# Mixture-of-experts layer in a two-layer network: first product turned and fed with one weight load per tile, two indirect DMAs in flight, routing of later batches placed by hand

## The chip, the cores and the metric

One core of one Trainium2 chip runs the whole network in one launch. The metric is the device time in microseconds (us) of that launch. The engines are PE (TensorE, matmuls; PEld is its weight load), DVE (VectorE), ACT (ScalarE), POOL (GpSimd) and SP (SyncE, which here issues all plain DMAs; POOL issues the indirect ones). Each engine runs its own queue in order, and they meet at semaphores.

## What is computed

The input is four sequences (batches 0 to 3) of 512 tokens with 128 features. Four blocks follow one another, each `x = x + block(layernorm(x))`:

```python
x = x + attn0(ln(x))                     # 16 heads of 8, causal
x = x + moe(ln(x))
x = x + attn1(ln(x))                     # rotary, one key and value head
x = x + fp4_ffn(ln(x))                   # both operands quantised to FP4 blocks

def moe(x):
    # 8 experts, the 2 nearest centroids of a token by hyperbolic distance
    xh = project(x @ Wp + bp)
    w, i = softmax(top2(-arccosh(1 + 2 * diff_sq / denom)))
    h = gelu(x @ W1[e] + b1[e])          # 128 -> 512, exact gelu
    return sum(w * (h @ W2[e] + b2[e]))  # 512 -> 128, the token's two experts alone
```

## The kernel before

**One order for all engines.** `network_order` (L235) makes a single list of steps; each engine walks through it and issues its own part of every step. A step's name, such as ("M", "H", 3), stands for the product H of expert tile 3. So moving a step in the list moves its instructions on every engine's queue, SP's and POOL's included. `merged` interleaves two lists evenly; `with_round` hangs steps of other work behind an expert round.

**Attention.** `attention_order` (L91) makes one list per batch and layer: the scores S (PE) with their maxima (DVE, L828), the turned scores ST (PE) with their exponentials (ACT, L715), the values PV, the output turned (OT, ONT) and multiplied (WO). While layer 1's scores alternate with experts' tiles, the first 12 score units (`ALONE`) use one pair of PSUM banks, so each waits for the maxima of the one before.

**Routing.** For each batch b the steps are LN, NORM, XT (turn), XH (times Wp), SQ, DOT, R0 to R4 (distances, two nearest, shares), CNT and RANK (how many tokens of an expert stand ahead), and POS (`place_vector`, L1331): each token's slot in its expert's tiles. DVE does most of it in short linked operations; POOL does the powers (L1152, L1465, L1468) and the square. The second batch of a half also makes the table of the tiles' experts (`tid_i`, `hot`), and the semaphore `pos` is raised after all of it.

**Tiles.** Batches 0 and 1 are one half, 2 and 3 the other. A half has 23 tiles of 128 token slots, each for one expert, so 46 in all. SCAT (L1479, eight indirect DMAs a batch, POOL) writes normed rows to `pairs_scratch`; FILL (L911, SP) has zeroed it. GATH (L1491) fetches results, and COMB (L1326, DVE) adds them to x with the shares.

**A tile's round** (`experts_order`, L160; the PE part is `experts_tensor`, L1175): SP loads the tile's rows (XG, L1168, four buffers, issued four rounds ahead). REG (L1210) loads the expert's offset into a register of PE. XTT (L1217) turns the rows; DVE splits them into `x_hi` and `x_lo` (L1317, L1318), both float32r. H (L1230 to L1233) is three float32r products of 512 columns and one with a one-hot row for b1, out of all experts' weights, which lie in SBUF as `w_hi` and `w_lo`. ACT applies Gelu (L1275) to 512 columns. HT (L1239) turns the result in four transposes, ACT copies them (L1280), and Y (L1251) makes the second product in four fp32 matmuls and one row for b2 (L1253). ACT copies the output (L1285, one PSUM bank), and SP stores it (L1171, three buffers). The round with k in `experts_order` holds XTT of tile k+2, H of k+1, HT of k and Y of k-1; it is number k+2 of the list, and rounds are numbered by the list below.

**Weights.** At the start SP copies W1 within DRAM to `w1_scratch` (L1685), loads it in eight pieces of 256 KB during batch 1's attention (LOADE, L917), and ACT (L1092) and POOL (L1097) split it (WS) in the attention of batches 2 and 3. LOADX (L926) loads the second weights of the last two experts, whose place the scattered rows use first; LOADF (L930 to L932) loads the FP4 weights.

**Around the change.** Batch 1's routing stands in layer 0's last stage (batch 3's turned scores), with the scatters of batches 0 and 1. Batches 2 and 3 are routed in rounds 0 to 13 of the experts. Layer 1's first products for batch 0 hang on rounds 32 to 38, and its first scores are merged with the rounds from 40 on. Gathers of batches 2 and 3 follow the experts in two blocks of eight.

Of the kernel before, what the change touches and what calls it, by code (L numbers as in the profile page):

```python
# [38 lines left out]
P = 128  # L39
# [14 lines left out]
XG, YB = 4, 3  # L54
# [173 lines left out]

def merged(one, two):
# [5 lines left out]
def network_order():  # L235
# [23 lines left out]
    weights = [("SETUP", "WS", e, 0, 0) for e in range(E)]  # L259
# [4 lines left out]
    o += merged(merged(rest[1:] + last, route[0]), merged(weights, zeros[NTL:]))  # L264
    o += merged(rest3, route[1][:3] + scatter[0][:2])
    late = 5 * len(steps0[B]) // 8
    o += merged(of("A0", steps0[B][:late]), merged(route[1][3:], scatter[0][2:]))
    o += merged(of("A0", steps0[B][late:]) + of("A0", steps0[B + 1]), route[2][:2] + scatter[1]) + setup("LOADX", "LOADF")
# [10 lines left out]
    for r, names in enumerate((("XT",), ("XH", "SQ"), ("DOT",), ("R0",), ("R1", "RA", "RB"), ("R2", "R3"), ("R4",), ("CNT", "RANK"), ("POS",))):  # L279
        put(r, *((n, 2, 0, 0) for n in names))  # L280
    for r, names in ((0, ("LN",)), (1, ("NORM",)), (3, ("XT",)), (4, ("XH", "SQ")), (6, ("DOT",)), (7, ("R0",)), (9, ("R1", "RA", "RB")),
                     (10, ("R2", "R3")), (11, ("R4", "CNT")), (12, ("RANK",)), (13, ("POS",))):
        put(r, *((n, 3, 0, 0) for n in names))
    for m in range(2 * NB):
        put(9 + m * 5 // 8, pairs("SCAT", 2, m, 9 + m * 5 // 8))
        put(14 + m * 3 // 4, pairs("SCAT", 3, m, 14 + m * 3 // 4))
    for m, step in enumerate(quant):
        with_round[16 + 2 * m] += step
    at = NTL + 3
    for m in range(2 * NB):  # L290
        put(at + m // 2, pairs("GATH", 0, m, at + m // 2))
        put(at + 4 + m * 3 // 4, pairs("GATH", 1, m, at + 4 + m * 3 // 4))
    put(at + 5, *(("COMB", 0, t, 0) for t in range(NB)))
    for r, names in enumerate((("LN", "NORM"), ("XT", "Q"), ("QS", "QH"), ("K", "QM"), ("KS", "SPLITQ"), ("KH", "LOADA"), ("KM", "V"))):
        with_round[at + 6 + r] += of("A1", [step for n in names for step in first1 if step[:2] == (n, 0)])
    for t, r in enumerate((10, 11, 11, 12)):
        put(at + r, ("COMB", 1, t, 0))
    for r, n in ((12, "LN"), (13, "NORM")):
        with_round[at + r] += of("A1", [(n, 1, 0, 0)])
    o += flat(rounds[r] + with_round[r] for r in range(at + 14))  # L300
# [4 lines left out]
    o += merged(flat(rounds[at + 14:]), of("A1", s0[:early]))  # L305
    o += of("A1", s0[early:early + 2]) + gather[2] + of("A1", s0[early + 2:])
# [5 lines left out]
    o += gather[3]  # L312
    for step in steps1[1]:
# [9 lines left out]
def network(nc, z, wqkv, wout, cent, wp, bp, w1, b1, w2, b2, wq, bq, wk, bk, wv, bv, wo, bo,  # L323
            wg, wu, wd, rope_q, rope_k, pick, out):
    ctx = ExitStack()
    with ctx:
# [64 lines left out]
        w_hi = sb("w_hi", [P, E, F], F32R)  # L391
        w_lo = sb("w_lo", [P, E, F], F32R)
# [13 lines left out]
        x_hi = sb("x_hi", [P, 2, P], F32R)  # L406
        x_lo = sb("x_lo", [P, 2, P], F32R)
# [26 lines left out]
        h_sb = pT0[:, 0:2 * F].rearrange("p (s c) -> p s c", s=2)  # L434
# [27 lines left out]
        w1i = nc.dram_tensor("w1_scratch", [E, P, F], F32).ap()  # L462
# [102 lines left out]
        def attention_tensor(pe, take, layer, name, b, g, u):  # L565
# [29 lines left out]
            elif name == "ST":  # L595
# [5 lines left out]
                if n == 0 and layer:  # L601
                    for read in ("hT", "yb", "xsplit"):
# [298 lines left out]
        def setup_sync(sp, name, c):  # L901
# [11 lines left out]
            elif name == "LOADE":  # L913

                if c == 0:
                    sp.wait_ge(ld_b, 16 * 5)
                sp.dma_start(w_lo[:, c, :].bitcast(F32), w1i[c]).then_inc(ld_we, 16)  # L917
                if c < E - 2:
                    sp.dma_start(w2_sb[:, c], w2[c].rearrange("(c p) n -> p c n", p=P)).then_inc(ld_we, 16)
            elif name == "LOADX":  # L920

                sp.wait_ge(ld_e, 32)
                sp.wait_ge(scat, 16 * 2 * TH)
# [70 lines left out]
        def setup_vector(dve, name, c):  # L994
# [15 lines left out]
            elif name == "BROWS":  # L1010
                dve.wait_ge(ld_b, 16 * 5)
# [75 lines left out]
        def setup_scalar(act, name, c):  # L1087
            if name == "WS":

                if c == 0:  # L1090
                    act.wait_ge(ld_we, 16 * (2 * E - 2))
                act.activation(w_hi[:, c, :], w_lo[:, c, :].bitcast(F32), ACT.Copy).then_inc(M["wupper"], 1)  # L1092

        def setup_gpsimd(pool, name, c):
            if name == "WS":
                pool.wait_ge(M["wupper"], c + 1)
# [717 lines left out]
```

## Time and profile before

| | us |
|---|---|
| median of three runs | 695.59 (694.75 to 698.32) |
| the profiled execution | 692.14 |
| its span, first to last instruction | 690.4 |
| share of the span, PE / DVE / ACT / POOL busy | 83 / 68 / 49 / 32% |
| layer 0's attention, to the first expert product | 0 to 257.4 |
| the 46 expert tiles, with routing and layer 1's first steps | 257.4 to 420.4 |
| layer 1's attention and the FP4 block | 420.4 to 690.4 |

The profile is of one execution. Durations below are its own, and its 692.14 us, not the median, is the time that a sum over them is made against. A busy PE can still be waiting inside, because matmuls overlap: the start of one to the start of the next is what it costs. Idle time of an engine that others don't wait for costs nothing.

### The profile page before, as it was taken

How to read it: one execution, taken by the hardware profiler on the slowest of the kernel's cores; microseconds unless marked ns; L12 is line 12 of the kernel's file. 1: busy time of each engine (PE TensorE's matmuls, PEld its weight loads, DVE VectorE, ACT ScalarE, POOL GpSimd, SP SyncE). 2: the span in 40 equal slices, each digit the busy share in tenths (PEclk: the TensorE clock that was granted, in tenths of full speed). 3: DMA queues.
4: the chain of work that ended last, by engine and by line, in shares of the span. 5: the costliest groups of instructions: out<-in, count | busy, mean ns of one | idle time of the engine just before them, and what ended most of it. 6: DMA issues, size and time to landing. Idle time of an engine off the chain costs nothing.

```text
span 690.4 us, 12847 instructions
## 1 busy us (share of the span) xinstructions
PE 576.3 (83%) x4451; PEld 391.4 (57%) x4502; DVE 466.8 (68%) x1155; ACT 338.6 (49%) x654; POOL 222.2 (32%) x224
## 2 busy tenths in 40 slices
PE   3586999999888869979988799488988999887775
PEld 1343566566555348868966566244655666445544
DVE  4689787858883625765555566947876878565981
ACT  2021767667666545435535132346656666765221
POOL 6411010222234332361454025612021102234784
PEclk9999999999999989999999899979999999999987
DMA  8527786855412131122224014203103110000001
GB/s 258 139 51 182 170 238 138 165 146 105 89 38 60 40 108 29 54 74 66 78 70 115 10 31 120 65 25 92 28 25 96 38 37 27 14 14 1 15 17 30
DMA packets 51294, 53.43 MB, mean 77 GB/s; under 512 B 6975, under 2 KB 44081, under 8 KB 51201
## 3 DMA queue, kind: packets, MB, share of 16 engines
q1 hardware_dynamic: 49185, 48.42, 27.4%
q0 software_dynamic: 2048, 4.20, 2.2%
q8 instruction: 38, 0.62, 0.4%
q14 instruction: 23, 0.19, 0.1%
HBM read 33.56 MB, written 21.10 MB: 79 GB/s over the span
## 4 chain that ended last, share of the span: by engine, by line
PE 38%; DVE 15%; POOL 4%; issue 4%; ACT 3%; DMA 1%; SPq 1%; POOLq 0%; DVEq 0%; ACTq 0%
PE ps L632 5%; PE ps L1251 5%; DVE mx L828 4%; PE ps L589 4%; PE ps L613 4%; PE ps L1239 2%; PE ps L1535 2%; PE ps L658 2%; PE ps L592 2%; PE ps L616 1%; ACT pT L715 1%; PE ps L1230 1%; DVE xn L1145 1%; PE ps L1232 1%; PE ps L1231 1%
## 5 line engine op out<-in xcount | busy, mean ns | idle before, releaser
L828 DVE TENSOR_REDUCE mx<-ps 128x2 f32<-128x1024 f32 (+2 forms) x192 | 196.0, 1040 | 67.0 <-PE ps L592 65.9
L715 ACT ACTIVATE pT<-ps 128x512 f32<-128x512 f32 x320 | 182.8, 596 | 54.1 <-PE ps L616 50.5
L592 PE MATMUL ps<-mask_qk,identb 128*128 128x128 bf16 (+2 forms) x352 | 87.8, 250 | 3.5 <-DVE mx L828 1.6
L616 PE MATMUL ps<-mask_kq,identb 128*128 128x128 bf16 (+1 forms) x320 | 81.6, 255 | 4.5 <-issue 2.6
L632 PE MATMUL ps<-pT,vA 128*32 128x512 f32 (+3 forms) x1024 | 79.5, 446 | 1.4 <-ACT pT L715 1.4
L613 PE MATMUL ps<-stB,kA 128*128 128x384 bf16 (+3 forms) x241 | 56.2, 301 | 11.1 <-ACT pT L715 10.7
L589 PE MATMUL ps<-stA 128*128 128x384 bf16 (+3 forms) x247 | 56.5, 309 | 6.7 <-DVE mx L828 3.3
L589 PE MATMUL ps<-kA,stA 128*128 128x384 bf16 (+3 forms) x245 | 54.6, 304 | 8.6 <-DVE mx L828 8.4
L613 PE MATMUL ps<-stB 128*128 128x384 bf16 (+3 forms) x240 | 55.7, 300 | 5.6 <-ACT pT L715 4.4
L632 PEld LDWEIGHTS ps<-pT,vA 128*32 128x32 f32 x1024 | 40.9, 112 | 32.9 <-issue 21.8
L1275 ACT ACTIVATE pT<-ps 128x512 f32<-128x512 f32 x46 | 27.4, 595 | 61.0 <-PE ps L1233 60.9
L1251 PE MATMUL ps<-w_sb,pT 128*128 x368 | 49.9, 279 | 0.8 <-ACT pT L1285 0.8
L1251 PEld LDWEIGHTS ps<-w_sb,pT 128*128 128x128 f32 x368 | 45.8, 195 | 1.9 <-issue 1.8
L756 ACT ACTIVATE oT<-ps 128x512 f32<-128x512 f32 x32 | 19.1, 597 | 51.4 <-PE ps L632 51.4
L613 PEld LDWEIGHTS ps<-stB,kA 128*128 128x128 bf16 x256 | 21.5, 99 | 37.3 <-ACT pT L715 25.2
L589 PEld LDWEIGHTS ps<-stA 128*128 128x128 bf16 x256 | 24.3, 101 | 28.3 <-issue 12.0
L589 PEld LDWEIGHTS ps<-kA,stA 128*128 128x128 bf16 x256 | 23.7, 100 | 26.8 <-DVE mx L828 10.2
L616 PEld LDWEIGHTS ps<-mask_kq,identb 128*128 128x128 bf16 x320 | 31.8, 99 | 11.1 <-issue 1.4
L613 PEld LDWEIGHTS ps<-stB 128*128 128x128 bf16 x256 | 22.2, 99 | 27.7 <-ACT pT L715 15.0
L592 PEld LDWEIGHTS ps<-mask_qk,identb 128*128 128x128 bf16 x352 | 35.4, 101 | 2.4 <-issue 0.6
L722 ACT ACTIVATE mrow<-ps 12x512 bf16<-12x512 f32 x32 | 18.6, 580 | 28.4 <-PE ps L640 28.2
L869 POOL TENSOR_TENSOR part<-q,part 128x512 bf16<-128x512 f32 x8 | 9.2, 1164 | 60.6 <-ACT part L746 60.6
(300 smaller groups left out, 1136.0 us busy)
## 6 DMA issues: line engine op xcount, KB each, us to landing
stA<-stack_scratch SPq DMA_DIRECT2D x48, 192.0 KB, 3.3
stB<-stack_scratch SPq DMA_DIRECT2D x48, 192.0 KB, 4.2
stack_scratch<-part SPq DMA_DIRECT2D x12, 384.0 KB, 3.2
stack_scratch<-part SPq DMA_DIRECT2D x12, 256.0 KB, 3.1
pairs_scratch<-b1r SPq DMA_DIRECT2D x46, 64.0 KB
pT<-pairs_scratch SPq DMA_DIRECT2D x46, 64.0 KB, 2.0
outs_scratch<-pT SPq DMA_DIRECT2D x46, 64.0 KB
w_lo<-w_scratch SPq DMA_DIRECT2D x8, 256.0 KB, 3.6
```

Source lines behind the costliest of these rows:

```text
L589: pe.matmul(ps[:, bank, at:at + w], stA[:, 0, h, qb * P:w], kk[:, 0:w], start=(at == 0), stop=False)
L592: last = pe.matmul(diagonal, identb[:], mask_qk[:].unsqueeze(1).broadcast_to([P, per, P]), start=False, stop=True)
L613: last = pe.matmul(bank[:, at:at + w], kk[:, kb * P:(kb + 1) * P], stB[:, 0, h, kb * P:T], start=(at == 0), stop=False)
L616: last = pe.matmul(blocks, identb[:], mask_kq[:].unsqueeze(1).broadcast_to(blocks.shape), start=False, stop=True)
L632: last = pe.matmul(ps[VW * j:VW * (j + 1), O_BANK, kb * P:T], vA[:, kb, g * HG + j if layer == 0 else 0, :], pT[:, g % 2, j, off:off + w], ...
L658: pe.matmul(misc[0:m, :], w[:], xnT[:], start=True, stop=True).then_inc(a[name.lower()], 1)
L715: act.activation(dst_, src, ACT.Exp, scale=SCALE).then_inc(a["ex"], 1)
L722: act.activation(mrow[32 * (g % 2):32 * (g % 2) + 3 * HG, :], misc[0:3 * HG, :], ACT.Copy).then_inc(a["negm"], 1)
L756: act.activation(oT[:], ps[:, O_BANK, :], ACT.Copy).then_inc(a["oTs"], 1)
L828: nc.vector.tensor_reduce(mx[:, g % 2, qb, heads[0]:heads[0] + nh], src, AX.X, ALU.max).then_inc(a["maxd"], 1)
L1251: pe.matmul(o, hT[:, n % 2, c * P:(c + 1) * P], w2e[:, bass.ds(tiles[n] + c * D, D)], start=(c == 0), stop=False)
L1275: act.activation(h_sb[:, n % 2, :], ps[:, S_BANK[1] + n % 2, :], ACT.Gelu).then_inc(M["ge"], 1)
```

## The change

**The product is turned.** H takes a tile's weights as the stationary operand and the turned rows as the moving one, in fp32, so its result has features on partitions and HT goes away. The bias b1 then belongs to partitions: a step BIAS makes it for all tiles of a half (`b1T`), and four Gelus of 128 columns add it. DVE copies the turned rows (one copy, no split). Four turned buffers and two PSUM banks let XTT run a round further ahead.

**Each tile's weights are loaded.** The step W on SP reads the tile's offset into a register and loads 256 KB of W1 into one of five buffers. The DRAM copy, the eight loads and the split are gone.

**Two indirect DMAs in flight.** SCAT and GATH each have one semaphore for each of a token's two experts, and wait for the one before of that kind to land. COMB waits for its own rows alone.

**The order.** POS raises `pos` behind the positions and once more behind the tile table. Batch 1's routing and the scatters are placed by hand in layer 0's last stage (`placed`), batch 2's routing up to RB with them. The first row tiles, weights and BIAS come ahead of layer 0's last values (PV); the first transposes and the first product come between its last steps. The rest of routing, the scatters, gathers, sums and layer 1's first steps get new rounds; layer 1's first scores are merged with the last four rounds; the last two blocks of gathers are merged into layer 1's steps. LOADF moves into round 4.

```diff
-XG, YB = 4, 3
+XG, YB, XT_, WR = 4, 3, 4, 5
...
-    for k in range(-2, last + 1):
+    for k in range(-2, last):
         o = []
         if k == -2:
             o += [("XG", n, 0, 0) for n in range(XG)]
+            o += [("W", n, 0, 0) for n in range(WR - 1)]
+        elif k + WR < last:
+            o.append(("W", k + WR, 0, 0))
         if k + 2 < last:
-            o += [("REG", k + 2, 0, 0), ("XTT", k + 2, 0, 0)]
+            o.append(("REG", k + 2, 0, 0))
+        o += [("XTT", n, 0, 0) for n in range(last) if k == max(n - 2 - (2 <= n % NTL), -2)]
         if 0 <= k + 1 < last:
             o.append(("H", k + 1, 0, 0))
-        if 0 <= k < last:
-            o.append(("HT", k, 0, 0))
-        if k >= 1:
-            o.append(("Y", k - 1, 0, 0))
+        if k >= 0:
+            o.append(("Y", k, 0, 0))
...
+    blocks = {0: routing(1, "XH", "SQ"), 2: scatter[0][2:3], 5: routing(1, "DOT", "R0"), 7: scatter[0][3:4], 8: routing(1, "R1", "RA", "RB"),
+              10: scatter[0][4:5], 12: routing(1, "R2", "R3"), 14: scatter[0][5:6], 17: scatter[0][6:], 18: routing(1, "R4", "CNT"),
+              output + 1: routing(1, "RANK", "POS"), value[1]: scatter[1][:2] + routing(2, "LN", "NORM"), value[1] + 3: scatter[1][2:5],
+              value[2] - 2: routing(2, "XT"), value[2] + 1: scatter[1][5:7] + routing(2, "XH", "SQ"), value[2] + 4: scatter[1][7:],
+              value[2] + 6: routing(2, "DOT", "R0"), value[2] + 8: routing(2, "R1", "RA", "RB")}
+    o += placed(of("A0", main), blocks)
     rounds = [of("M", r) for r in experts_order()]
+    sent = rounds[0][:XG + WR - 1] + of("M", [("BIAS", 1, 0, 0)])
+
+    pv, ot, ont, wo = of("A0", steps0[B + 1])
+    o += sent + setup("LOADX") + [pv, ot] + rounds[0][XG + WR - 1:] + [ont] + routing(2, "R2", "R3") + rounds[1] + [wo]
...
+    for r, b, names in ((2, 3, ("LN",)), (2, 2, ("R4", "CNT")), (3, 3, ("NORM",)), (3, 2, ("RANK",)), (4, 3, ("XT",)), (4, 2, ("POS",)),
+                        (5, 3, ("XH", "SQ")), (6, 3, ("DOT", "R0")), (7, 3, ("R1", "RA", "RB")), (8, 3, ("R2", "R3")), (10, 3, ("R4", "CNT")),
+                        (11, 3, ("RANK",)), (12, 3, ("POS",))):
+        put(r, *((n, b, 0, 0) for n in names))
+    with_round[4] += setup("LOADF")
     for m in range(2 * NB):
-        put(9 + m * 5 // 8, pairs("SCAT", 2, m, 9 + m * 5 // 8))
-        put(14 + m * 3 // 4, pairs("SCAT", 3, m, 14 + m * 3 // 4))
+        put(6 + m, pairs("SCAT", 2, m, 1))
+        put(14 + m // 2, pairs("SCAT", 3, m, 1))
+    put(20, ("BIAS", 3, 0, 0))
...
-    o += merged(flat(rounds[at + 14:]), of("A1", s0[:early]))
-    o += of("A1", s0[early:early + 2]) + gather[2] + of("A1", s0[early + 2:])
+    o += merged(flat(rounds[at + 19:]), of("A1", s0[:early]))
+    o += of("A1", s0[early:early + 2]) + merged(of("A1", s0[early + 2:]), gather[2])
...
             elif name == "LOADE":
-
-                if c == 0:
-                    sp.wait_ge(ld_b, 16 * 5)
-                sp.dma_start(w_lo[:, c, :].bitcast(F32), w1i[c]).then_inc(ld_we, 16)
...
+            elif name == "W":
+
+                hf, k = n // NTL, n % NTL
+                if k == 0:
+                    sp.wait_ge(M["pos"], tabled(hf))
+                if n >= WR:
+                    sp.wait_ge(M["h"], n - WR + 1)
+                at = sp.value_load(tid_i[0:1, hf, k:k + 1], min_val=0, max_val=(E - 1) * F)
+                quarters = w1.rearrange("e d (q r) -> (e d q) r", q=FC)
+                sp.dma_start(wr[:, n % WR, :], quarters[bass.ds(at, F), :].rearrange("(d q) r -> d (q r)", q=FC)).then_inc(ld_h[n % WR], 16)
...
+            elif name == "BIAS":
+
+                hf = b // 2
+                pe.wait_ge(M["pos"], tabled(hf))
+                take(M["b1T"], hf + 1)
+                for c in range(FC):
+                    last = pe.matmul(misc[:, c * NTL:(c + 1) * NTL], b1r[:, c * P:(c + 1) * P].bitcast(F32), hot[:, hf, :].bitcast(F32),
+                                     start=True, stop=True)
+                last.then_inc(M["bias"], 1)
...
             elif name == "H":
...
-                pe.matmul(bank, x_hi[:, n % 2, :], whi, start=True, stop=False)
-                pe.matmul(bank, x_hi[:, n % 2, :], wlo, start=False, stop=False)
-                pe.matmul(bank, x_lo[:, n % 2, :], whi, start=False, stop=False)
-                pe.matmul(bank, hot[:, hf, k:k + 1].broadcast_to([P, P]), b1r[:], start=False, stop=True).then_inc(M["h"], 1)
-            elif name == "HT":
-                pe.wait_ge(M["ge"], n + 1)
-                if n:
-                    pe.wait_ge(M["hT"], n)
+                pe.wait_ge(ld_h[n % WR], 16 * (n // WR + 1))
                 for c in range(FC):
-                    last = pe.transpose(ps[:, ST_BANK[0], c * P:(c + 1) * P], h_sb[:, n % 2, c * P:(c + 1) * P], ident[:])
-                last.then_inc(M["ht"], 1)
+                    last = pe.matmul(ps[:, S_BANK[1] + n % 2, c * P:(c + 1) * P], wr[:, n % WR, c * P:(c + 1) * P],
+                                     x_t[:, n % XT_, :], start=True, stop=True)
+                last.then_inc(M["h"], 1)
...
-                act.activation(h_sb[:, n % 2, :], ps[:, S_BANK[1] + n % 2, :], ACT.Gelu).then_inc(M["ge"], 1)
...
+                for c in range(FC):
+                    ins = act.activation(hT[:, n % 2, c * P:(c + 1) * P], ps[:, S_BANK[1] + n % 2, c * P:(c + 1) * P], ACT.Gelu,
+                                         bias=b1T[:, hf, c, k:k + 1])
+                ins.then_inc(M["ge"], 1)
...
-                link(v, v.tensor_copy(x_hi[:, n % 2, :], turned))
-                v.tensor_tensor(x_lo[:, n % 2, :], turned, x_hi[:, n % 2, :].bitcast(F32),
-                                ALU.subtract).then_inc(M["xsplit"], 1)
+                v.tensor_copy(x_t[:, n % XT_, :], turned(n)).then_inc(M["xT"], 1)
...
-            ins = v.tensor_copy(pos_i[:, b], pos[:])
+            v.tensor_copy(pos_i[:, b], pos[:]).then_inc(M["pos"], 1)
...
-                    g_.indirect_dma_start(xs_d[hf], at, xe[hf][:, row, :], None).then_inc(scat, 16)
+                    if b or t:
+                        pool.wait_ge(scat[k], 16 * (b * NB + t))
+                    g_.indirect_dma_start(xs_d[hf], at, xe[hf][:, row, :], None).then_inc(scat[k], 16)
...
-                    g_.indirect_dma_start(yg[hf][k][:, row, :], None, ys_d[hf], at).then_inc(ld_yg[b % 2], 16)
+                    if b or t:
+                        pool.wait_ge(ld_yg[k], 16 * (b * NB + t))
+                    g_.indirect_dma_start(yg[hf][k][:, row, :], None, ys_d[hf], at).then_inc(ld_yg[k], 16)
```

## Rows read from the trace of the kernel before

**Rows 1.** The page, busy time of each engine, its share of the span, instructions.
```profile
PE 576.3 (83%) x4451; PEld 391.4 (57%) x4502; DVE 466.8 (68%) x1155; ACT 338.6 (49%) x654; POOL 222.2 (32%) x224
```
**Rows 2.** Windows: stretch, length, five engines' busy time (instructions), PEclk, DMA share, GB/s.
```profile
70.00:140.00 70.00, 65.65 (x601) 42.87 (x610) 53.84 (x102) 48.87 (x90) 9.04 (x10) 0.99 0.79 185
...
200.00:257.40 57.40, 46.02 (x384) 26.24 (x389) 26.62 (x109) 32.98 (x60) 21.76 (x23) 0.92 0.23 64
257.40:303.00 45.60, 40.46 (x280) 35.09 (x280) 31.23 (x155) 21.68 (x44) 16.57 (x16) 0.98 0.18 52
303.00:350.50 47.50, 47.37 (x333) 42.67 (x333) 25.69 (x76) 24.59 (x54) 19.43 (x20) 0.96 0.26 75
350.50:380.00 29.50, 24.25 (x150) 18.68 (x150) 16.44 (x51) 12.13 (x27) 12.69 (x13) 1.00 0.32 88
380.00:420.40 40.40, 34.00 (x212) 25.51 (x215) 22.09 (x42) 13.60 (x30) 8.36 (x8) 0.92 0.09 25
```
**Rows 3.** Timeline of PE, one tile's round: start, us, engine, line, operation, operands, count.
```profile
312.19 0.30 PE L1217 MATMUL ps<-ident,pT 128*128 128x128 f32 x1
312.24 0.47 PE L1230 MATMUL ps<-w_hi,x_hi 128*128 x1
...
313.69 1.06 PE L1251 MATMUL ps<-w_sb,pT 128*128 x8
...
314.64 0.30 PE L1217 MATMUL ps<-ident,pT 128*128 128x128 f32 x1
```
**Rows 4.** Timelines of DVE, POOL, SP and PE where layer 0's attention ends.
```profile
233.11 0.17 DVE L1380 CAST pos_i<-pos 128x8 int32<-128x8 f32 x1
...
236.94 1.04 POOL L1152 TENSOR_TENSOR rstd<-veps,half 128x4 f32<-128x4 f32 x1
238.18 1.09 POOL L1479 DMA_INDIRECT pairs_scratch<-w_sb,pos_i  x1 [0.20 <-issue]
...
247.14 0.96 POOL L1479 DMA_INDIRECT pairs_scratch<-w_sb,pos_i  x1 [0.30 <-issue]
...
252.98 4.91 SPq L1168 DMA_DIRECT2D pT<-pairs_scratch  x6
...
257.43 0.79 PE L1230 MATMUL ps<-w_hi,x_hi 128*128 x1
```
**Rows 5.** Lines of PE, 257.4 to 420.4: group, count, busy us, mean ns, idle.
```profile
L1192 PE MATMUL ps<-cpT,q 128*128 128x8 f32 x16 | 2.9, 255 | 0.4 <-POOL q L1462 0.4
```
**Rows 6.** ACT by line: count, ns min/median/max, first and last start, shape.
```profile
L1270 ACT ACTIVATE q<-ps,cols x4: 687/687/689, 143.7 to 270.4; 128x512 f32<-128x512 f32 x4
...
L1263 ACT ACTIVATE q<-ps x4: 597/598/605, 138.4 to 267.1; 128x512 f32<-128x512 f32 x4
...
L1285 ACT ACTIVATE pT<-ps x46: 253/277/281, 266.6 to 420.4; 128x128 f32<-128x128 f32 x46
```
**Rows 7.** The same of SP's issues and PE's register load; the landing is L917's.
```profile
L1168 SPq DMA_DIRECT2D pT<-pairs_scratch x46: 320/432/1852, 253.0 to 396.4; - x46
...
L1171 SPq DMA_DIRECT2D outs_scratch<-pT x46: 319/320/425, 266.9 to 420.7; - x46
...
L917 SPq DMA_DIRECT2D w_lo<-w_scratch x8: 343/390/747, 70.1 to 103.0; - x8
...
DMA to landing us min/median/max: 2.7/3.6/5.3
...
L1210 PEldq TENSOR_LOAD <-tid_i x46: 296/310/572, 252.3 to 406.2; - x46
```
**Rows 8.** Landing of L1479's indirect DMAs; then ten fills in the timeline of SP.
```profile
DMA to landing us min/median/max: 2.2/2.3/4.3
...
112.44 7.22 SPq L911 DMA_DIRECT2D pairs_scratch<-b1r  x10
```
**Rows 9.** Waits, 380 to 420.4: who waited for whom, us in total, times, longest.
```profile
DVE mx L828 <- PE ps L592: 11.6, 11, 2.3
```
**Rows 10.** Timeline of DVE: the first sum over batch 2's gathered rows.
```profile
437.40 0.34 DVE L1326 SCALAR_TENSOR_TENSOR x<-vraw,share,x 128x128 f32<-128x128 f32 x1
```

More of the change, by code:

```diff
@@ L226, in fp4_order, with placed @@
     return o + rest(m) + [("DA", n // pairs, n % pairs, 0) for n in (m - 1, m)]
+def placed(main, blocks):
+    o = []
+    for i, step in enumerate(main):
+        o += blocks.get(i, []) + [step]
+    return o
 def merged(one, two):
@@ L263, in network_order, with routing @@
     last, rest3 = upto(of("A0", steps0[3]), ("A0", "S", 3, 3, 0))
-    o += merged(merged(rest[1:] + last, route[0]), merged(weights, zeros[NTL:]))
+    o += merged(merged(rest[1:] + last, route[0]), zeros[NTL:])
+    def routing(b, *names):
+        return of("M", [(n, b, 0, 0) for n in names])
     o += merged(rest3, route[1][:3] + scatter[0][:2])
-    late = 5 * len(steps0[B]) // 8
-    o += merged(of("A0", steps0[B][:late]), merged(route[1][3:], scatter[0][2:]))
-    o += merged(of("A0", steps0[B][late:]) + of("A0", steps0[B + 1]), route[2][:2] + scatter[1]) + setup("LOADX", "LOADF")
+    main = steps0[B]
+    value, output = [main.index(("PV", B - 1, g, 0)) for g in range(3)], main.index(("WO", B - 2, 0, 0))
+    blocks = {0: routing(1, "XH", "SQ"), 2: scatter[0][2:3], 5: routing(1, "DOT", "R0"), 7: scatter[0][3:4], 8: routing(1, "R1", "RA", "RB"),
[4 more added lines that the diff above has]
+    o += placed(of("A0", main), blocks)
     rounds = [of("M", r) for r in experts_order()]
+    sent = rounds[0][:XG + WR - 1] + of("M", [("BIAS", 1, 0, 0)])
+    pv, ot, ont, wo = of("A0", steps0[B + 1])
+    o += sent + setup("LOADX") + [pv, ot] + rounds[0][XG + WR - 1:] + [ont] + routing(2, "R2", "R3") + rounds[1] + [wo]
     quant = [[("SETUP", n, c, 0, 0)] for c in range(3) for n in ("QW", "QV", "TW")]
@@ L293, in network_order @@
[L293 to L296, printed above, removed]
+        put(at, pairs("GATH", 0, m, at))
+        put(at + 7, pairs("GATH", 1, m, at + 7))
+    for t, r in enumerate((4, 6, 7, 9)):
+        put(at + r, ("COMB", 0, t, 0))
@@ L297, in network_order @@
+    for r, names in enumerate((("LN",), ("NORM",), ("XT",), ("Q",), ("QS", "QH"), ("K", "QM"), ("KS", "SPLITQ"), ("KH", "LOADA"), ("KM", "V"))):
+        with_round[at + 9 + r] += of("A1", [step for n in names for step in first1 if step[:2] == (n, 0)])
+    for t, r in enumerate((14, 15, 16, 17)):
         put(at + r, ("COMB", 1, t, 0))
-    for r, n in ((12, "LN"), (13, "NORM")):
+    for r, n in ((17, "LN"), (18, "NORM")):
         with_round[at + r] += of("A1", [(n, 1, 0, 0)])
-    o += flat(rounds[r] + with_round[r] for r in range(at + 14))
+    o += flat(rounds[r] + with_round[r] for r in range(2, at + 19))
@@ L601, in attention_tensor @@
                 if n == 0 and layer:
-                    for read in ("hT", "yb", "xsplit"):
+                    for read in ("yb", "xT"):
                         pe.wait_ge(M[read], HALVES * NTL)
@@ L922, in setup_sync @@
                 sp.wait_ge(ld_e, 32)
-                sp.wait_ge(scat, 16 * 2 * TH)
+                for k in range(2):
+                    sp.wait_ge(scat[k], 16 * TH)
                 sp.wait_ge(N["xt"], B + 2)
@@ L1162, in experts_sync @@
                 if n % NTL == 0:
-                    sp.wait_ge(scat, 16 * 2 * TH * (hf + 1))
+                    for c in range(2):
+                        sp.wait_ge(scat[c], 16 * TH * (hf + 1))
                 if n == 0:
@@ L1726, in _ @@
                     attention_scalar(act, int(stage[1]), *step)
-                elif stage == "SETUP":
-                    setup_scalar(act, *step[:2])
                 elif stage == "M":
```

104 lines of the change are left out of this document (43 added, 61 removed).

## The prediction

> **What bounds the kernel now.** I read the page first. PE is busy for 83% of the span and no other engine for more than 68% [rows 1], so what the change takes off PE counts wherever PE is the one that others wait for. Then the windows, cut where the work changes. The experts run from 257.4 to 420.4 us, 163.0 us for 46 tiles, with 146.1 us of PE busy and 16.9 idle [rows 2]. In the second of their four windows (303 to 350.5, B below; A, C and D are the others) PE is busy for 47.37 of 47.50 us: nothing but its own instructions sets the pace, and DVE, ACT and DMA are half idle or more. In A and C routing and layer 1's first products stand between the tiles, and PE waits for 5.1 and 5.3 us. In D the scores of layer 1 alternate with DVE's maxima: DVE waits 11.6 us for PE, in 11 waits [rows 9], and PE idles for 6.4. Before the experts, from 200 to 257.4, PE idles for 11.4 us. The timeline of PE then gives a tile's round in B: 312.19 to 314.64, that is 2.45 us [rows 3].
>
> **The tile on PE.** A round's split product (four matmuls of 512 columns) and the four transposes behind it stand from 312.24 to 313.69: 1.45 us, all removed [rows 3]. Added are four fp32 matmuls of 128 by 128, each two instructions. The second product has the same eight and one row for b2, and takes 313.69 to 314.64, 0.95 us. Eight ninths are 0.84; with the b2 row counted as nothing it is 0.95; I take 0.89. The round becomes 2.45 - 1.45 + 0.89 = 1.89 us, 0.56 less; for 46 tiles **-25.8 us**.
>
> **The tile on ACT.** Gelu of 512 columns and a copy of 512 go; four Gelus of 128 with a bias from SBUF come. A 128-column ACTIVATE takes 277 ns; a bias vector adds 687 - 598 = 89 ns [rows 6]; so 4 x 0.366 = 1.46 us, with the output's copy 1.74. That is under 1.89, but the copy frees the one bank that the next second product writes, and it queues behind the Gelus on ACT: up to 0.15 us a round can show, and any ACT work of layer 1 in C shows sooner than now.
>
> **The tile on SP.** Today SP issues a row tile (432 ns) and an output store (320 ns). The weights add a register load, seen on PE's queue as 310 ns (572 at most), and an issue of 256 KB like L917's, 390 ns [rows 7]: 1.45 us together. The bound check and address arithmetic that come with the register are not shown for SP. Below they cost nothing; above I let the weight issue cost what POOL's issue with computed addresses does, (247.14 - 238.18) / 7 = 1.28 us [rows 4], and the load its 572 ns: 2.6 us. I take 1.9, nearer the plain issues, because the DMA has one address and not 128: level with PE's round. The SP queue is in order, so the wait for a free weight slot holds row tiles and stores behind it; that slot was freed a round earlier. A load lands 3.6 us after its issue (5.3 at most) [rows 7] and is issued some four rounds, 7.6 us, ahead.
>
> The Trainium skill (DMA: Bandwidth & Descriptors, section "Latency and other measured facts") states a floor of about 600 ns for a `tensor_load`. PE's loads here, at a median of 310, do not agree with it. By it SP's round would be 2.2 us; B's 19 rounds would take 41.8 instead of 38.9, and the forecast would be 674.
>
> **DMA.** A tile moves 384 KB instead of 128. At the 185 GB/s that the chip held from 70 to 140 us [rows 2] that is 2.1 us; B's rounds cannot be much under 2.0 on average. Before the experts a DRAM copy of 2 MB, its 2 MB reload and the hi/lo split on ACT and POOL vanish. PE was 94% busy from 70 to 140, so I take nothing there (bounds -3 to +1).
>
> **The start.** Batch 1's positions are ready at 233.28, but the scatter starts at 238.18, behind the tile table on DVE and behind batch 2's power on POOL (236.94 to 237.98) [rows 4]. The change signals right behind the positions and puts two scatters ahead of that power: 4.8 us sooner. The limit of two in flight costs nothing: two issues take 2.56 us and one lands in 2.3 [rows 4, 8]; where one lands late, routing's squares and powers queue behind it on POOL, and DVE's next routing step waits for those. Batch 2's power and square now stand between the scatters: +2.4. The last one lands at 247.14 - 4.8 + 2.4 + 2.3 = 247.0 instead of 249.4. The seven setup loads that SP issued ahead of the row tiles move behind the first weights (LOADX) and into round 4 (LOADF), so row tiles start at 247.0 instead of 252.98. The first weights follow four row tiles: 247.0 + 1.7 + 0.7 + 3.6 = 253.0, when the first product can start (257.43 now): **-4.4 us**, between -8 and 0. Late next are LOADX's second-product weights, issued behind four weight loads: 247.0 + 1.7 + 4 x 0.7 + 0.8 + 3.6 = 256, about when the first second product comes.
>
> **Order of work.** Batch 2's routing moves into layer 0's tail. Its PE part (half of L1192's 2.9 us [rows 5], as much for the norms beside them) is 3 us: **-3.0** in A; the 11.4 idle us before 257.4 cover it, and without that cover it would return there. The turned bias costs **+0.5** in the experts. A tile's copy out of PSUM on DVE is one operation instead of two.
>
> **Idle time of PE.** It was 16.9 us. Shorter tiles hide less: routing on DVE in A must fit into rounds of 1.9, ACT and SP have some 0.1 us of slack in B, and in D only four rounds stand between twelve score units that use one pair of banks. I take 25, **+8.1**; bounds 10 and 45 us (the second if D's 6.4 and A's 5.1 triple and B loses 10).
>
> By window: A 38.8, B 38.9 (2.04 a round), C 26, D 39.2, together 142.8 instead of 163.0. Behind the experts eight gathers of batch 2 take some 12 us with the landing of the last and are first needed 17 us after 420.4 [rows 10]: nothing, with +3 as the bound if they land late.
>
> **Sum.** -4.4 - 25.8 - 3.0 + 0.5 + 8.1 = -24.6 us. The profiled execution took 692.14 us and would take 667.5; the median of the runs, 695.59, is 3.45 above it, so I forecast **671 us** (658 to 684 by itself).
>
> **Rivals.**
> SP paces the experts: its round is 2.6 us. B becomes 19 x 2.6 = 49.4, 10.5 more; A, C and D are already above 2.6 a round. 681 us. For it: the unseen arithmetic; against: SP's plain issues take a third of a round. Chance 0.18.
> The idle time shrinks, since no DVE-linked split is left between transpose and product and a tile is turned two rounds ahead: 10 us instead of 25. 656 us. Chance 0.15.
> The start gains nothing: scatters land in 4.3 us, the longest seen [rows 8], so each of four pairs takes 2 us more, or routing in the tail holds up PE. 676 to 679 us. Chance 0.06.
> Slower: the weight traffic paces the tiles. SP's ten fills of 64 KB took 7.22 us [rows 8], so 384 KB at that rate take 4.3 us; 41 rounds are then 176 us instead of the 104 of A, B and C, and the kernel takes 744 us. It ends up slower from a round of (104 + 24.6) / 41 = 3.1 us, 125 GB/s. Against it: the 185 GB/s above, with smaller pieces. Chance 0.11.
> The change does not do what it says: weights arrive late or in A routing sets every round as now, and gains and waits cancel. 693 to 698 us. Chance 0.04.
>
> **Numbers.** The forecast has 0.46. The range of 653 to 690 leaves out the slow rival, the one of no change and a part of the fast one, 0.2 together; its ends are the bounds of the idle time (10 and 45 us) about the sum. A measurement of this kernel tells about 0.5% from no change: faster by more has 0.46 + 0.18 + 0.15 + 0.06 = 0.85, within it 0.04, slower 0.11.
>
> **What would show it.** Right: transposes of row tiles 1.9 to 2.1 us apart where nothing else runs; the first product near 253; biased ACTIVATEs of 128 columns near 366 ns; the last second product near 396; PE idle of about 25 us in the stage. Wrong: the first product waiting for its weights round after round (DMA rival), SP issues without gaps and rounds of 2.3 or more (SP rival), or PE waiting for ACT's output copy.

## The result, and the profile after

The changed kernel takes 686.64 us (median of 10 runs, 684.30 to 688.52); the kernel before, beside it on the same chip, 695.31 (10 runs, 689.94 to 700.90). The ratio is 0.9877, 95% interval 0.9844 to 0.9910: faster by 8.7 us, where 24.6 were forecast. The profiled execution took 686.38 us, with a span of 684.7 against 690.4 before: 5.7 us less, to which the account below is made.

The page first (engines as in [rows 1]), then windows (columns as in [rows 2]). They are cut at events of this kernel: the first product at 252.93, tile 22's row transpose, the last tile ahead of the long gap of PE, the last second product ahead of layer 1's scores, the last second product.

```profile
PE 557.6 (81%) x4467; PEld 382.3 (56%) x4518; DVE 450.2 (66%) x1111; ACT 333.4 (49%) x738; POOL 211.7 (31%) x216
```
```profile
200.00:252.90 52.90, 43.29 (x358) 24.18 (x360) 24.65 (x118) 29.32 (x53) 21.52 (x22) 0.94 0.26 74
252.90:302.40 49.50, 46.49 (x403) 44.72 (x402) 30.64 (x141) 28.59 (x103) 20.27 (x20) 1.00 0.66 182
302.40:339.40 37.00, 31.97 (x276) 30.84 (x276) 17.08 (x55) 19.35 (x75) 11.69 (x12) 1.00 0.66 178
339.40:376.00 36.60, 24.66 (x164) 21.04 (x164) 9.44 (x24) 13.00 (x46) 14.08 (x14) 0.81 0.40 112
376.00:414.30 38.30, 24.88 (x130) 16.06 (x133) 22.10 (x42) 7.77 (x24) 7.25 (x7) 0.78 0.15 37
...
252.90:414.30 161.40, 128.00 (x971) 112.66 (x974) 79.25 (x260) 68.72 (x244) 53.29 (x53) 0.90 0.48 131
```

PE's busy time fell by 18.7 us (576.3 to 557.6), yet the span lost only 5.7: the rest became idle time. In the experts PE was busy for 146.1 of 163.0 us [rows 2] and is now busy for 128.00 of 161.40, so 33.4 us are idle instead of 16.9. It is not spread evenly: from 252.9 to 302.4 PE idles for 3.0 us, from 339.4 to 376.0 for 11.9 of 36.6. The waits of PE from 252.9 to 414.3 (who waited for whom: us in total, times, longest) name it:

```profile
PE ps L670 <- DVE xn L1154: 11.7, 1, 11.7
PE ps L612 <- DVE mx L851: 6.1, 4, 2.1
PE ps L1252 <- DMA pT<-pairs_scratch: 4.8, 4, 2.8
PE ps L615 <- DMA stA<-stack_scratch: 4.5, 1, 4.5
```

One wait of 11.7 us: L670 turns layer 1's first normalized rows and needs DVE's L1154. DVE in turn waited for POOL, whose timeline shows what stood in its queue (start, us, then the instruction; in brackets the idle time before it and its releaser; the last line is DVE's):

```profile
318.68 1.01 POOL L1524 DMA_INDIRECT vraw<-outs_scratch,pos_i  x1 [13.21 <-DMA outs_scratch<-pT]
319.99 1.09 POOL L1524 DMA_INDIRECT on_all<-outs_scratch,pos_i  x1 [0.31 <-issue]
323.26 1.06 POOL L1524 DMA_INDIRECT vraw<-outs_scratch,pos_i  x1 [2.18 <-DMA vraw<-outs_scratch,pos_i]
324.63 0.94 POOL L1524 DMA_INDIRECT on_all<-outs_scratch,pos_i  x1 [0.30 <-PE ps L1252]
...
349.77 0.94 POOL L1524 DMA_INDIRECT on_all<-outs_scratch,pos_i  x1 [0.90 <-DMA on_all<-outs_scratch,pos_i]
350.75 0.25 POOL L1160 TENSOR_SCALAR veps<-mv 128x4 f32<-128x4 f32 x1
351.08 1.04 POOL L1161 TENSOR_TENSOR rstd<-veps,half 128x4 f32<-128x4 f32 x1
...
352.16 1.14 DVE L1154 SCALAR_TENSOR_TENSOR xn<-x,mv,rstd 128x128 f32<-128x128 f32 x4 [12.96 <-POOL rstd L1161]
```

Sixteen gathers of batches 0 and 1 take from 318.68 to 350.7. Gathers of one kind (first or second choice) come 4.2 us apart in the mean, because each waits for the landing of the one before it; the LayerNorm power L1161 stands behind all of them. Its input from DVE was there at 339. A gather's step also waits for a row transpose on PE (L1252), and the profile names that at some of them; but the last one asked for, tile 31's, starts at 325.99, so the later gathers wait for landings. PE then shows the stop and what follows it:

```profile
341.35 0.31 PE L1278 MATMUL ps<-b2r,hot 128*128 128x128 f32 x1
353.36 1.11 PE L670 MATMUL ps<-ident,xn 128*128 128x128 f32 x4 [11.70 <-DVE xn L1154]
...
354.48 1.92 PE L1263 MATMUL ps<-x_t,wr 128*128 128x128 f32 x8
...
359.67 1.06 PE L1263 MATMUL ps<-x_t,wr 128*128 128x128 f32 x8
```
```profile
330.00:341.60 11.60, 11.30 (x99) 1.00 0.76 213
341.60:345.00 3.40, 0.06 (x1) 1.00 0.71 182
345.00:349.00 4.00, 0.00 (x0) 0.58 0.41 117
349.00:353.30 4.30, 0.00 (x0) 0.50 0.12 31
353.30:355.00 1.70, 1.65 (x8) 0.50 0.00 0
355.00:357.00 2.00, 2.00 (x11) 0.50 0.00 0
357.00:359.00 2.00, 2.00 (x9) 0.50 0.00 0
359.00:362.00 3.00, 3.00 (x22) 0.95 0.42 103
```

The second fence has PE alone: length, busy, granted clock, DMA. After the stop the same eight matmuls take 1.92 us at a granted clock of 0.50 (1.2 GHz) and 1.06 once it is 1.00 again (2.4 GHz).

Where nothing stands between tiles, PE's timeline answers to [rows 3]. The fences behind it each have one line of the kernel as in [rows 6, 7]: the Gelu, SP's register load, and the weight loads with their landing.

```profile
292.93 0.30 PE L1252 MATMUL ps<-ident,pT 128*128 128x128 f32 x1
293.07 1.12 PE L1263 MATMUL ps<-x_t,wr 128*128 128x128 f32 x8
294.02 1.06 PE L1276 MATMUL ps<-w_sb,pT 128*128 x8
294.83 0.31 PE L1278 MATMUL ps<-b2r,hot 128*128 128x128 f32 x1
294.98 0.30 PE L1252 MATMUL ps<-ident,pT 128*128 128x128 f32 x1
```
```profile
L1307 ACT ACTIVATE pT<-ps,b1T x184: 349/367/378, 254.3 to 408.5; 128x128 f32<-128x128 f32 x184
```
```profile
L1190 SPq TENSOR_LOAD <-tid_i x46: 262/300/882, 244.7 to 376.3; - x46
```
```profile
L1192 SPq DMA_DIRECT2D wr<-in_L_ffn_W_dram x46: 338/348/372, 245.7 to 377.0; - x46
...
DMA to landing us min/median/max: 2.5/2.9/4.6
```

A round is 1.98 to 2.05 us of PE without a gap, a biased Gelu 367 ns, a weight load lands 2.9 us after its issue, and the register load in front of it takes 300 ns.

### The profile page after: what moved, and what is told of

It is laid out like the page before. It is cut to its first block, busy times and chain, and to the rows that moved or that the text cites. A ratio compares the mean times of both kernels' runs of the same rounds, so it can differ in the third digit from the quotient of the medians.

```text
span 684.7 us, 13051 instructions
## 1 busy us (share of the span) xinstructions
PE 557.6 (81%) x4467; PEld 382.3 (56%) x4518; DVE 450.2 (66%) x1111; ACT 333.4 (49%) x738; POOL 211.7 (31%) x216
## 4 chain that ended last, share of the span: by engine, by line
PE 28%; DVE 10%; DMA 6%; POOL 4%; issue 4%; ACT 4%; SPq 0%; POOLq 0%; DVEq 0%; ACTq 0%
PE ps L655 5%; PE ps L636 4%; PE ps L612 3%; DVE mx L851 3%; PE ps L1263 2%; PE ps L1568 2%; PE ps L681 2%; PE ps L1276 2%; DMA pT<-pairs_scratch 2%; DMA w_sb<-outs_scratch,pos_i 1%; DMA on_all<-outs_scratch,pos_i 1%; PE ps L639 1%; ACT pT L738 1%; PE ps L615 1%; DVE xn L1154 1%
## 5 line engine op out<-in xcount | busy, mean ns | idle before, releaser
L738 ACT ACTIVATE pT<-ps 128x512 f32<-128x512 f32 x320 | 183.0, 596 | 57.1 <-PE ps L639 53.7
L1307 ACT ACTIVATE pT<-ps,b1T 128x128 f32<-128x128 f32 x184 | 52.4, 368 | 54.4 <-PE ps L1263 54.4
L636 PE MATMUL ps<-stB,kA 128*128 128x384 bf16 (+3 forms) x241 | 56.1, 301 | 11.1 <-ACT pT L738 10.8
L612 PE MATMUL ps<-kA,stA 128*128 128x384 bf16 (+3 forms) x245 | 56.2, 310 | 9.8 <-DVE mx L851 9.5
L612 PE MATMUL ps<-stA 128*128 128x384 bf16 (+3 forms) x247 | 55.1, 303 | 6.8 <-DVE mx L851 3.7
L1263 PE MATMUL ps<-x_t,wr 128*128 128x128 f32 x368 | 52.2, 287 | 0.0
L1263 PEld LDWEIGHTS ps<-x_t,wr 128*128 128x128 f32 x368 | 47.7, 202 | 1.6 <-issue 1.1
L612 PEld LDWEIGHTS ps<-stA 128*128 128x128 bf16 x256 | 24.0, 99 | 27.7 <-issue 10.6
```

The costliest lines, as they stand in the source:

```text
L612: pe.matmul(ps[:, bank, at:at + w], stA[:, 0, h, qb * P:w], kk[:, 0:w], start=(at == 0), stop=False)
L636: last = pe.matmul(bank[:, at:at + w], kk[:, kb * P:(kb + 1) * P], stB[:, 0, h, kb * P:T], start=(at == 0), stop=False)
L738: act.activation(dst_, src, ACT.Exp, scale=SCALE).then_inc(a["ex"], 1)
L1263: last = pe.matmul(ps[:, S_BANK[1] + n % 2, c * P:(c + 1) * P], wr[:, n % WR, c * P:(c + 1) * P], x_t[:, n % XT_, :], start=True, stop=True)
L1307: ins = act.activation(hT[:, n % 2, c * P:(c + 1) * P], ps[:, S_BANK[1] + n % 2, c * P:(c + 1) * P], ACT.Gelu, bias=b1T[:, hf, c, k:k + 1])
```

## The experiments

Each ratio is to the kernel before on the same chip, with its 95% interval. As the mark for them the changed kernel ran once more, unedited.

> The changed kernel as it is, on the same chip as the runs beside it, as the mark for them: ratio 0.984 to 0.991 as before. If the scatters' limit costs 3 us by itself, this lies 0.4% above the kernel with free scatters (0.9883); if not, at the same ratio.

684.24 us, ratio 0.9870 (0.9837 to 0.9902), as in the first comparison.

**No limit on the gathers.**

```diff
-                    if b or t:
-                        pool.wait_ge(ld_yg[k], 16 * (b * NB + t))
-                    g_.indirect_dma_start(yg[hf][k][:, row, :], None, ys_d[hf], at).then_inc(ld_yg[k], 16)
+                    g_.indirect_dma_start(yg[hf][k][:, row, :], None, ys_d[hf], at).then_inc(ld_yg[b % 2], 16)
-                for k in range(2):
-                    dve.wait_ge(ld_yg[k], 16 * (b * NB + e + 1))
+                if e == 0:
+                    dve.wait_ge(ld_yg[b % 2], 16 * 2 * NB * (b // 2 + 1))
-    for t, r in enumerate((4, 6, 7, 9)):
+    for t, r in enumerate((8, 8, 9, 9)):
```

> The changed kernel with the limit of two in flight taken from the gathers alone; batch 0's four sums stand in rounds 33 and 34, behind the landing of the whole batch. Theory (the limit makes each gather of a batch wait 2 to 4 us for the landing of one before it, and layer 1's first LayerNorm power stands behind them in POOL's queue): 16 gathers take about 16 x 1.3 = 21 us instead of 32, the power comes near 340 instead of 351, PE's idle stretch of 11.7 us before 353.4 shrinks to under 3 us, and the kernel takes 674 to 680 us. Rival (the loss belongs to stage D, where only four tile rounds stand between twelve score units and their maxima): the power comes earlier all the same, but D gets longer by as much, and the time stays within 683 to 688 us.

674.07 us, ratio 0.9736 (0.9699 to 0.9773). The gathers come 1.25 us apart, from 320.4 to 339.2, the power starts at 341.5, and PE has no stop above 1.2 us between 312 and 364. The last gather and the power:

```profile
339.22 0.94 POOL L1522 DMA_INDIRECT on_all<-outs_scratch,pos_i  x1 [0.30 <-issue]
...
341.47 1.04 POOL L1161 TENSOR_TENSOR rstd<-veps,half 128x4 f32<-128x4 f32 x1
```

The rival had expected the next stage to get longer by what was won; it does not.

**No limit on the scatters.**

```diff
-                    if b or t:
-                        pool.wait_ge(scat[k], 16 * (b * NB + t))
```

> The changed kernel with the limit taken from the scatters alone. Theory: the last scatter of batch 3 is issued near 297 instead of 304.5, the 6.9 us between the transposes of tiles 22 and 23 become 2 to 3, the first gather starts some 5 us sooner, and the kernel takes 680 to 683 us. Rival (the half boundary is held by something else, the tile table or the stores): within 684 to 688 us. Second rival (free scatters meet the weight traffic and the row tiles of the first half land late): no gain, and more than 2.2 us between transposes from 275 to 300.

684.20 us, ratio 0.9883 (0.9841 to 0.9925). The last scatter is issued at 296.34 instead of 304.51 and the gathers start at 315.7; the profiled span is 3.0 us shorter, but the ratio is that of the changed kernel. The forecast saving does not show in the times: 684.2 us lies in the rival's range. The 6.9 us between the transposes of tiles 22 and 23 became 5.2, not 2 to 3.

**No limit on either** (both edits above).

> The changed kernel without the limit on scatters and gathers. Theory: both gains add up, since the boundary sets when the gathers start: 667 to 676 us, with PE's idle time from 253 to the last second product under 35 us. Rival (stage D paces): 680 us or more, with the chain of scores and maxima as long as it is now.

670.07 us, ratio 0.9697 (0.9660 to 0.9734), in the theory's range; the interval overlaps that of free gathers alone (0.9699 to 0.9773). Its windows, cut at the same events as the last three above, and the sum:

```profile
304.90:340.20 35.30, 31.97 (x277) 30.93 (x277) 16.70 (x54) 19.49 (x75) 16.38 (x18) 1.00 0.74 189
340.20:362.90 22.70, 21.84 (x164) 18.43 (x164) 9.50 (x24) 12.90 (x46) 7.61 (x7) 1.00 0.60 171
362.90:401.30 38.40, 24.66 (x129) 15.69 (x133) 22.05 (x42) 7.73 (x23) 7.26 (x7) 0.78 0.14 35
...
254.20:401.30 147.10, 125.24 (x971) 109.80 (x974) 79.53 (x260) 68.78 (x244) 53.75 (x53) 0.94 0.53 144
```

The same 164 instructions of PE that took 36.6 us in the changed kernel take 22.7: 11.1 us less idle and 2.8 less busy, the second since the clock is 1.00 and not 0.81. The window of the scores takes 38.4 us against 38.3. So the limit's cost lies ahead of the scores, not in them. From the first product to the last second product it is 147.1 us instead of 161.4, with 21.9 us idle.

**The limit alone, added to the kernel before**, in its order of work, with the sums still waiting for a whole batch.

```diff
-        scat = sem("scat")
+        scat = [sem(f"scat{k}") for k in range(2)]
+                    if b or t:
+                        pool.wait_ge(scat[k], 16 * (b * NB + t))
...
+                    if b or t:
+                        pool.wait_ge(ld_yg[k], 16 * (b * NB + t))
-                    dve.wait_ge(ld_yg[b % 2], 16 * 2 * NB * (b // 2 + 1))
+                    for k in range(2):
+                        dve.wait_ge(ld_yg[k], 16 * NB * (b + 1))
```

> The kernel before with nothing but the limit of two in flight on scatters and gathers added. Theory: there a round is 2.45 us and the gathers of one batch are spread over four rounds, so a landing of 2.3 to 3 us costs less: 0 to 5 us slower than before. Rival (the limit costs nothing anywhere, as the prediction had it): within 2 us of before.

702.23 us, ratio 1.0152 (1.0128 to 1.0176): slower by 10.6 us, twice the upper end of the theory and far from the rival. The landing of the gathers from 330 to 375, and two of one kind:

```profile
DMA to landing us min/median/max: 2.5/2.6/2.7
```
```profile
340.37 0.95 POOL L1499 DMA_INDIRECT vraw<-outs_scratch,pos_i  x1 [1.10 <-PE ps L1219]
341.63 1.23 POOL L1499 DMA_INDIRECT on_all<-outs_scratch,pos_i  x1 [0.30 <-issue]
343.65 0.95 POOL L1499 DMA_INDIRECT vraw<-outs_scratch,pos_i  x1 [0.79 <-DMA vraw<-outs_scratch,pos_i]
```

Even without weight traffic a pair takes 3.28 us, not the 2.56 of its two issues: 2.6 to land and some 0.7 until the next issue begins. In this profile the experts end 4.4 us later and the span behind them is 3.7 us longer; the last gather is issued at 453.7 and not at 441.5.

**Order only, limit kept.** Batch 1's gathers go behind the power, its sums one round later.

```diff
-        put(at + 7, pairs("GATH", 1, m, at + 7))
+        put(at + 10 + m // 2, pairs("GATH", 1, m, at + 10 + m // 2))
-    for t, r in enumerate((14, 15, 16, 17)):
+    for t, r in enumerate((15, 16, 17, 18)):
-    for r, n in ((17, "LN"), (18, "NORM")):
+    for r, n in ((18, "LN"), (18, "NORM")):
```

> The changed kernel with the limit kept and batch 1's gathers moved behind layer 1's first LayerNorm power in POOL's queue, two per round from round 35 (its sums one round later). Theory (the loss is the limit times the place in POOL's queue): the power comes near 338 instead of 351, the 11.7 us stretch of PE shrinks to under 3 us, and the kernel takes 0.965 to 0.978 of before, near what free gathers gave. Rival (a limited gather holds whatever stands behind it: now POOL's additions for layer 1's keys and queries wait in its place): the first stretch goes, but another of 5 us or more opens between 345 and 375, and the ratio stays at 0.98 to 0.99.

680.23 us, ratio 0.9827 (0.9799 to 0.9856). The power starts at 342.0 and the old stop is gone, but the rival is right about what comes next. POOL, ACT and PE of this kernel:

```profile
356.07 0.94 POOL L1524 DMA_INDIRECT on_all<-outs_scratch,pos_i  x1 [0.38 <-issue]
357.04 1.27 POOL L898 TENSOR_TENSOR q<-q 128x512 f32<-128x512 f32 x1
358.34 0.63 ACT L765 ACTIVATE part<-q 128x512 bf16<-128x512 f32 x1 [7.81 <-POOL q L898]
358.87 1.12 ACT L1307 ACTIVATE pT<-ps,b1T 128x128 f32<-128x128 f32 x4
...
360.40 1.85 PE L1276 MATMUL ps<-w_sb,pT 128*128 x7 [5.25 <-ACT pT L1314]
```

POOL's addition L898 for layer 1 now stands behind the last limited gather; ACT waits 7.81 us for it with a tile's Gelu behind that wait, and PE waits 5.25 us for the Gelu (the named releaser, the copy L1314 of the tile before, had ended at 350.5). The ratio lies in the rival's range: by the medians, moving the gathers won a third of what freeing them did (0.987 to 0.983, against 0.974), though its interval overlaps that of the changed kernel (0.9837 to 0.9902).

**Weights for five tiles only, limit kept.** Tiles from the sixth on load nothing and use the five weights in the ring.

```diff
                 if n >= WR:
-                    sp.wait_ge(M["h"], n - WR + 1)
+                    return
-                pe.wait_ge(ld_h[n % WR], 16 * (n // WR + 1))
+                pe.wait_ge(ld_h[n % WR], 16)
```

> The changed kernel, limit kept, in which only the first five tiles load weights and all later ones use these five (so the first product of the other tiles takes other tiles' weights); 10.5 MB of traffic and the register work on SP are left out. Theory (part of what a limited gather waits for is the weight traffic: pairs of gathers came 4.1 us apart in the changed kernel, 3.3 in the kernel before with the limit added): pairs come 3.0 to 3.5 us apart, the LayerNorm power 5 to 9 us sooner than in the changed kernel, ratio 0.975 to 0.982. Rival (the landing is the same without traffic, the limit alone counts): pairs 4 us apart or more, ratio 0.984 to 0.990. If SP or the weights paced the rounds, transposes would now come under 1.95 us apart.

676.94 us, ratio 0.9781 (0.9743 to 0.9818). The sixteen gathers are issued from 318.87 to 344.76, 3.5 us apart for one kind instead of 4.2, the power starts 5.0 us sooner, PE's longest stop is 7.7 us and not 11.7. So the weight traffic is part of what a limited gather costs, as the theory had it. Transposes still come 2.0 to 2.2 us apart from 315 to 326: neither SP nor the weights pace the rounds.

**The same five weights without the limit.**

> The kernel without the limit, with the same five weights for all tiles. Theory (PE paces the rounds by its own 2.03 us, and without the limit nothing waits for the weight traffic): ratio 0.965 to 0.971, the same as with the weights loaded (0.9697). Rival (traffic still holds row tiles and gathers): 0.960 or less.

666.85 us, ratio 0.9636 (0.9607 to 0.9666), against 0.9697 with all weights. It lies between the two expectations, and its interval just meets the other's (0.9660 to 0.9734): the traffic is probably not free even without the limit. Fourteen tiles (transposes of tiles 23 to 37) take 27.3 us here and 30.2 with the weights; over the whole stage PE waits 0.8 us for row tiles (once) here and 4.7 us (nine times) there.

**Better orders without the limit.** The row tiles of the second half's start are issued as all others, four rounds ahead:

```diff
-        late = [NTL + 2 * (n - NTL - 2), NTL + 2 * (n - NTL - 2) + 1] if NTL + 2 <= n < NTL + 4 else []
-        if n < last and not NTL <= n < NTL + XG:
-            late = [n]
+        late = [n] if n < last else []
```

> No limit on scatters and gathers, and the row tiles 23 to 26 of the second half issued in the same rounds as all others (four rounds ahead of their transposes instead of two). Theory (with the scatters done by 301, tile 23 waits only for its own late issue, which stands behind the store of tile 19): the 5.1 us between the transposes of tiles 22 and 23 become 2 to 3, everything behind moves up by 2 to 3 us, ratio 0.962 to 0.968. Rival (the scatters still decide, and now hold weights and stores behind the row tile on SP): ratio 0.968 to 0.975.

670.25 us, ratio 0.9689 (0.9665 to 0.9714): not told apart from 0.9697, so the theory's saving does not show. PE no longer waits at the half's boundary; the 4.1 us left between the two transposes are the products of two tiles that stand between them. Then, on top of it, layer 1's first steps two rounds earlier, so that six rounds are left beside the scores:

```diff
-        put(at + 7, pairs("GATH", 1, m, at + 7))
+        put(at + 8, pairs("GATH", 1, m, at + 8))
-        with_round[at + 9 + r] += of("A1", [step for n in names for step in first1 if step[:2] == (n, 0)])
+        with_round[at + 7 + r] += of("A1", [step for n in names for step in first1 if step[:2] == (n, 0)])
...
-    o += merged(flat(rounds[at + 19:]), of("A1", s0[:early]))
+    o += merged(flat(rounds[at + 17:]), of("A1", s0[:early]))
```

> As the kernel with free transfers and early row tiles, and layer 1's first steps two rounds earlier, batch 1's gathers behind their power, so that six tile rounds and not four stand between layer 1's first twelve score units. Theory (what is left of the idle time is D, where PE waits 7.2 us for maxima with four rounds as cover): two to four us less idle in D, ratio 0.955 to 0.964. Rival (maxima on DVE set D whatever stands between): within 0.3% of the kernel with early row tiles.

671.46 us, ratio 0.9687 (0.9654 to 0.9719): the rival. The waits of PE from 355 to 402 are those of the kernel with free transfers (7.2 and 3.8 there):

```profile
PE ps L610 <- DVE mx L849: 7.4, 5, 2.8
PE ps L613 <- DMA stA<-stack_scratch: 3.4, 1, 3.4
```

Last, the two rounds in one piece ahead of the first score unit:

```diff
-    o += merged(flat(rounds[at + 17:]), of("A1", s0[:early]))
+    o += flat(rounds[at + 17:at + 19]) + merged(flat(rounds[at + 19:]), of("A1", s0[:early]))
```

> As the kernel with free transfers, early row tiles and layer 1's first steps two rounds earlier, but the two rounds won stand in one piece ahead of layer 1's first score unit, to cover the 3.4 us in which PE waits for that unit's loaded operand. Theory: this wait goes and the ratio falls by 0.003 to 0.006, to 0.963 to 0.966. Rival (DVE, with sums, LayerNorm and maxima, is late next): the wait for the operand becomes one for maxima and the ratio stays at 0.967 to 0.970.

667.36 us, ratio 0.9666 (0.9627 to 0.9704). The 3.4 us are gone from PE's waits; from 350 to 397 it waits 6.3 us for maxima and 2.3 for row tiles. Of the versions with all weights it has the lowest time and beats both kernels, but its interval holds the ratios of the two before it.

## Why the prediction was right and where it failed

The span was to fall by 24.6 us and fell by 5.7; with the limit taken away it falls by 21.0 (690.4 to 669.4). So most of the miss, 15.3 of 18.9 us, is one step.

**The step that failed** is "The limit of two in flight costs nothing: two issues take 2.56 us and one lands in 2.3 [rows 4, 8]". Three things were wrong in it. The 0.7 us from a landing to the next issue were left out (the chain that ended last has 0.70 three times, at 342.05, 345.89 and 349.08), so that even without the weights a pair takes 3.3 us. The landing was that of the kernel before; under the weights that this same change sends it is 3.4 us in the median (2.4 to 3.9, from 310 to 375), and a pair takes 4.2. And the wait was weighed only at the scatters, where it named the squares and powers behind it on POOL; at the gathers, where layer 1's power stands behind sixteen of them, the question was not asked. Seven intervals between eight pairs, 4.2 - 2.5 us longer each, are 11.9 us; the stop is 11.7 (without either limit PE comes to L670 at 342.20 and does not stop, so all of the delay shows). The runs show each part: with the gathers free 0.974 instead of 0.987, with both free 0.970, with the limit but most weight loads left out 0.978, and with other steps behind the gathers the stop passes to those.

**Idle time of PE**, taken as 25 us between 10 and 45: 33.4 measured, 21.9 without the limit. The value taken was near what is left without the limit; the long stop came on top. The upper bound was added up wrongly: three times D's 6.4 and A's 5.1, with C's 5.3 and 10 for B, are 50 us and not 45. The range's ends mix two sums as well: 10 and 45 us of idle time give 656 and 691 about the forecast of 671, and 652.5 and 687.5 about the 667.5 of the profile, where 653 and 690 stand.

**The tile on PE**, forecast at 1.89 us: 1.98 to 2.05, say 2.03, so 46 tiles save 19.3 us and not 25.8. The products were sized well (0.90 to 0.95 for the first, against 0.89; 0.96 for the second with its b2 row, against 0.95). The row transpose was not: 0.13 us from its start to the next instruction's, against 0.05 in [rows 3].

**PE's busy time in the experts** fell by 18.1 us (146.1 to 128.0), where tile, routing and bias were to give 28.3. The mis-sized tile takes 6.5 of these 10.2 and the lower clock behind the long stop 2.8 (24.66 less 21.84). The turned bias was put at 0.5 and takes 1.06 (L1241, from 301.30 to the next instruction at 302.36); 0.4 stay without a name. The window of the scores has a mean granted clock of 0.78, with the limit and without it, where D had 0.92 before [rows 2]; the forecast had no term for that, and no run shows what it costs.

**The start** is right in its number, 252.93 for 253.0, but not by its path. SP's issues in the changed kernel:

```profile
242.81 1.83 SPq L1182 DMA_DIRECT2D pT<-pairs_scratch  x4
245.71 3.71 SPq L1192 DMA_DIRECT2D wr<-in_L_ffn_W_dram  x4
249.60 0.95 SPq L946 DMA_DIRECT2D w_sb<-in_L_ffn_W_dram  x2
```

The scatters of batch 1 begin at 225.11, since its positions come sooner; the forecast kept the positions at 233.28 and so had 233.4. The last is issued at 240.12, behind a square on POOL (L1490) that waited 2.63 us for ACT. Row tiles start at 242.8, not 247.0, and by the landing of 3.3 us (the median of the first seven weight loads) the first weights are there near 249. PE comes to the first row transpose only at 251.25, behind the last pieces of layer 0's attention in its order: that set the start, not the weights.

**ACT** finishes four Gelus in 1.14 us, since they overlap, and the copy takes 0.29: 1.43 against 1.74; PE's second product waits for ACT twice in the stage, 2.0 us together. **SP**: four weight issues with their register work take 3.71 us, 0.93 each; with row tile and store (0.43 each, [rows 7] has 432 and 320 ns) a round is 1.8 us, against 1.9, and rounds of 2.05 us stay when the weight issue is left out. The Trainium skill (DMA: Bandwidth & Descriptors, "Latency and other measured facts") states about 600 ns as the floor of a `tensor_load`; SP's 46 loads take 300 ns in the median (262 to 882), so here the row was the better guide. **DMA** moved 178 to 182 GB/s from 252.9 to 339.4, near the 185 of the forecast; no wait of PE for weights stands among those above, and the rival of 744 us fell. Its price rested on 7.22 us for ten fills, which is the time that SP took to issue them [rows 8] and not a rate of the transfers.

**Behind the experts** the forecast was nothing: 270.4 us from the last second product to the end, 270.0 before.

Of the rivals none came about: SP does not pace, idle time did not shrink, the start gained its 4.5 us, the traffic does not set the length of a round, and the change does what it says. None of them named the gathers. What stays open is whether the scatters' limit costs anything by itself (3.0 us between two profiles, none in the times) and what the lower clock beside layer 1's scores costs.

## What to carry to other kernels

What a wait on a DMA cost here was set by what stood behind it on the issuing engine, not by the transfer alone: list the next steps of that engine at every place where the wait is put, and take the landing time under the traffic that the kernel will then have. Price a limit of two in flight as the landing plus the time to the next issue, against two issues: here 2.6 + 0.7 us against 2.5. Moving the limited transfers elsewhere helps only if nothing urgent is behind them there.

## What the hardware showed that was not expected

An indirect gather landed in 2.6 us in the median in the kernel before with the limit (57 GB/s over the experts) and in 3.4 beside the weights (131 GB/s); with most weight loads left out of the same kernel (68 GB/s) gathers of one kind came 3.5 us apart instead of 4.2. PE's clock was still granted at 1.00 up to 345, fell to 0.50 while it stood idle, and stayed there for some 6 us of unbroken work, so the stop cost 11.7 us and then 2.8 more. Four ACTIVATEs of 367 ns each finish in 1.14 us and not in 1.47.
